# Convolution of a vision tower: two float32r parts in one matmul instead of three bf16 parts in two

**Profile.** One profiled execution on the slowest core, in us unless ns is written; L12 is line 12 of the kernel. 1 busy time (PEld: TensorE's weight loads), 2 busy tenths in 40 slices (PEclk: granted clock), 3 DMA queues, 4 the chain that ended last, 5 costly groups with the idle time before them and its releaser, 6 DMA issues.

```text
span 6841.3 us, 173249 instructions
## 1 busy us (share of the span) xinstructions
PE 6373.3 (93%) x62762; PEld 5056.7 (74%) x62762; DVE 5923.9 (87%) x14883; ACT 5451.6 (80%) x16385; POOL 2923.2 (43%) x5791
## 2 busy tenths in 40 slices
PE   5999999999999999999999999999999999999997
PEld 4777777777777777777777777777777777777774
DVE  6888888888888888888888888888888888888884
ACT  5888888888888888888888888888888888888883
POOL 4444444444444444444444444444444444444441
PEclk9999999999999999999999999999999999999998
DMA  3333333333333333333333333333333333333330
GB/s 98 92 79 86 89 83 81 88 88 80 84 89 85 81 86 88 83 81 89 89 79 84 89 85 81 86 89 81 82 89 88 79 85 88 85 81 87 89 79 6
DMA packets 394353, 569.35 MB, mean 83 GB/s; under 512 B 261027, under 2 KB 338202, under 8 KB 338203
## 3 DMA queue, kind: packets, MB, share of 16 engines
q1 hardware_dynamic: 393499, 558.28, 31.5%
HBM read 487.62 MB, written 70.40 MB: 82 GB/s over the span
## 4 chain that ended last, share of the span: by engine, by line
PE 59%; ACT 29%; DVE 8%; issue 3%; SPq 0%; POOL 0%; DMA 0%; DVEq 0%; POOLq 0%
ACT onehot L458 26%; PE psum L968 18%; PE psum L329 13%; PE psum L330 10%; PE psum L341 8%; PE psum L802 4%; DVE negmx L410 2%; ACT expx L784 2%; DVE mixa L986 1%; PE psum L819 1%; PE psum L820 1%; PE psum L803 1%; DVE onehot L414 1%; DVE qk L789 1%; PE psum L818 1%
## 5 line engine op out<-in xcount | busy, mean ns | idle before, releaser
L458 ACT ACTIVATE onehot<-psum,negmx 128x196 bf16<-128x196 f32 x14592 | 5058.0, 470 | 977.5 <-DVE negmx L410 963.4
L410 DVE TENSOR_REDUCE negmx<-psum 128x2 f32<-128x392 f32 (+1 forms) x8320 | 4280.9, 554 | 201.8 <-PE psum L330 157.9
L329 PE MATMUL psum<-wA,patches 128*128 128x196 bf16 x16384 | 3373.1, 260 | 355.3 <-ACT onehot L458 247.2
L329 PEld LDWEIGHTS psum<-wA,patches 128*128 128x128 bf16 x16384 | 2494.1, 152 | 949.8 <-ACT onehot L458 636.5
L330 PE MATMUL psum<-wB,patches 128*128 128x196 bf16 x16384 | 3172.3, 248 | 0.0
L330 PEld LDWEIGHTS psum<-wB,patches 128*128 128x128 bf16 x16384 | 2568.9, 157 | 171.7 <-issue 170.3
L968 PE MATMUL psum<-wff,xT 128*98 128x384 f32 x4096 | 1540.0, 499 | 18.9 <-DVE mixb L986 12.9
L993 POOL TENSOR_TENSOR outb<-mixa,mixb 98x192 f32<-98x192 f32 x256 | 151.6, 592 | 2220.2 <-DVE mixb L986 1491.5
L968 PEld LDWEIGHTS psum<-wff,xT 128*98 128x98 f32 x4096 | 598.8, 166 | 388.5 <-issue 330.0
L341 PE MATMUL psum<-onehot,fs 128*32 128x196 bf16 x16384 | 630.4, 283 | 0.4 <-ACT onehot L458 0.3
L341 PEld LDWEIGHTS psum<-onehot,fs 128*32 128x32 bf16 x16384 | 517.5, 207 | 69.5 <-ACT onehot L458 0.9
(11 more groups left out here) (165 smaller groups left out, 5989.3 us busy)
## 6 DMA issues: line engine op xcount, KB each, us to landing
patches<-planes_pad SPq DMA_DIRECT2D x4608, 97.5 KB
planes_pad<-xs SPq DMA_DIRECT2D x128, 292.5 KB, 5.1
xin<-in_x SPq DMA_DIRECT2D x128, 192.0 KB, 2.8
out<-outb SPq DMA_DIRECT2D x128, 147.0 KB
planes_pad<-xs SPq DMA_DIRECT2D x128, 97.5 KB, 5.5
wff<-in_expert_wT SPq DMA_DIRECT2D x2, 576.0 KB
wqk<-in_Wq SPq DMA_DIRECT2D x1, 192.0 KB
wqk<-in_Wk SPq DMA_DIRECT2D x1, 192.0 KB
```

The costliest lines, as they stand in the source:

```text
L329: pe.matmul(out, tap_rows[par][:, :, w], wA[:, :], start=True, stop=False, skip_group_check=True)
L410: dve.tensor_reduce(negmx[:, ring(b, k), 0:m], src, AX.X, ALU.max, negate=True).then_inc(max_ready, 1)
L458: hot = act.activation(onehot[:, ring(b, k), t], logits[k % SLOTS][:, t * S:(t + 1) * S], ACT.Exp, bias=negmx[:, ring(b, k), t:t + 1])
```

**Timings so far.**

| what | value |
|---|---|
| median of 3 runs | 6833.38 us (6831.39 to 6838.25) |
| the profiled execution: time, span | 6843.14 us, 6841.3 us |
| TensorE busy | 6373.3 us, 93% of the span |
| VectorE busy | 5923.9 us, 87% |
| ScalarE busy | 5451.6 us, 80% |
| GpSimd busy | 2923.2 us, 43% |
| granted TensorE clock, mean | 0.995 |
| DMA | 569.35 MB, 83 GB/s, the hardware queue 31.5% of 16 engines' span |
| chain that ended last | PE 59%, ACT 29%, DVE 8%, issue 3% |

**Task.**

```python
# x: (128, 3, 128, 128) float32, conv_w: (196, 3, 3, 3), S = 196, D = 192
def tok(img, conv_w, conv_b, score_w, embed_w, embed_b):
    logits = conv_general_dilated(img, conv_w, (1, 1), 'SAME') + conv_b[None, :, None, None]
    labels = argmax(logits, axis=1)                              # one of 196 segments per pixel
    masks = (labels[:, None] == arange(S)[None, :, None, None])
    masked = img[:, None] * masks[:, :, None]
    score = einsum('bschw,c->bshw', masked, score_w)
    attn = softmax(score.reshape(B, S, -1), axis=-1).reshape(score.shape)
    pooled = einsum('bschw,bshw->bsc', masked, attn)
    feats = pooled @ embed_w + embed_b
    return feats * present[..., None]                            # present: the segment has a pixel
h = tok(x, ...)
h = h + linear_attention(layernorm(h))     # causal, 4 heads of 64, over the 196 segments
h = h + mixture_of_experts(layernorm(h))   # 8 experts of 192x192, best 2
```

**Modification.** The image is split in two float32r parts (high, low) and not in three bf16 parts; the twelve planes are high and low, twice. The weights are split in two as well: the first six planes meet the high part of the weights, the other six the low part, all in one tensor wK. So a tile takes one matmul of 110 rows, with patches and weights of type float32r. A tile is now a row of the image (the pixels' columns on the partitions). The score and the features need the image transposed for that: TensorE transposes the three channels, ScalarE copies them from PSUM to xt, and GpSimd's score and features read xt. The patches have one buffer in four blocks of 32 image rows; a block is loaded for the next image as soon as the convolution has read it. The places of some later stages among the groups move.

```diff
-PIECES = 4
+BLOCKS = 4
+BH = H // BLOCKS
+PARTS = 6
...
-    patches = sb("patches", [P, 2, H * PW], BF16)
+    patches = sb("patches", [P, BLOCKS, BH * PW], F32R)
     xin = sb("xin", [P, 2, C, W], F32)
-    xs = sb("xs", [P, 2, 9, PW], BF16)
-    xres = sb("xres", [P, C, W], F32)
+    xt = sb("xt", [P, 2, C, H], F32)
+    xs = sb("xs", [P, 2, PARTS, PW], F32R)
...
-    def sp_patches(sp, n, par):
-        sp.wait_ge(split_done, 2 * n + par + 1)
-        sp.dma_start(pad_v[par][:, 0:9, :], xs[:, par]).then_inc(planes_out[par], 16)
-        sp.dma_start(pad_v[par][:, 9:12, :], xs[:, par, 0:3]).then_inc(planes_out[par], 16)
+    def sp_planes(sp, b):
+        n, par = b // 2, b % 2
+        sp.wait_ge(split_done, b + 1)
+        for s in range(BLOCKS):
+            need(sp, patches_in[s], (b - 1) * (16 * TAPS))
+        sp.dma_start(pad_v[par][:, 0:PARTS, :], xs[:, par].bitcast(F32)).then_inc(planes_out[par], 16)
+        sp.dma_start(pad_v[par][:, PARTS:PLANES, :], xs[:, par].bitcast(F32)).then_inc(planes_out[par], 16)
         sp.wait_ge(planes_out[par], n * 32 + 32)
-        need(sp, image_done, 2 * n + par - 1)
+
+    def sp_block(sp, b, s):
+        par = b % 2
+        if b:
+            last = NG if s == BLOCKS - 1 else (s + 1) * BH // 2
+            sp.wait_ge(logits_ready, (b - 1) * NG + last)
         for j in range(TAPS):
-            off = (j // 3) * PW + j % 3
-            for s in range(PIECES):
-                lo, hi = s * H * PW // PIECES, (s + 1) * H * PW // PIECES
-                sp.dma_start(patches[j:TAPS * PLANES:TAPS, par, lo:hi],
-                             pad_d[par, :, off + lo:off + hi]).then_inc(patches_in[par], 16)
+            off = (j // 3 + s * BH) * PW + j % 3
+            sp.dma_start(patches[j:TAPS * PLANES:TAPS, s].bitcast(F32), pad_d[par, :, off:off + BH * PW]).then_inc(patches_in[s], 16)
...
     def pool_split(pool, n, par):
...
+        X, high, low = xin[:, par], xs[:, par, 0:C, 1:W + 1], xs[:, par, C:PARTS, 1:W + 1]
...
+        step(pool.tensor_tensor(high, X, zeros(C), ALU.add))
+        pool.tensor_tensor(low, X, high, ALU.subtract).then_inc(split_done, 1)
+
+    def pool_score(pool, n, par):
...
+        pool.wait_ge(xt_copied, b + 1)
...
-            w = STARTS[k] + t
-            out = logits[k % SLOTS][:, t * S:(t + 1) * S]
-            pe.matmul(out, tap_rows[par][:, :, w], wA[:, :], start=True, stop=False, skip_group_check=True)
-            mm = pe.matmul(out, tap_rows[par][:, :, w], wB[:, :], start=False, stop=True, skip_group_check=True)
+            h = STARTS[k] + t
+            s, row = h // BH, h % BH * PW
+            if row == 0:
+                pe.wait_ge(patches_in[s], (b + 1) * (16 * TAPS))
+            mm = pe.matmul(logits[k % SLOTS][:, t * S:(t + 1) * S], patches[:, s, row:row + W], wK[:, :],
+                           start=True, stop=True, skip_group_check=True)
...
+    def pe_xt(pe, b, par):
+
+        pe.wait_ge(x_in[par], (b // 2) * 16 + 16)
+        for c in range(C):
+            mm = pe.transpose(tot[:, P + c * H:P + (c + 1) * H], xin[:, par, c], identf[:, :])
+        mm.then_inc(xt_made, 1)
...
+    def act_xt_in(act, b, par):
+        act.wait_ge(xt_made, b + 1)
+        need(act, feats_ready, b - 1)
+        act.copy(xt[:, par].rearrange("p c h -> p (c h)"), tot[:, P:P + C * H]).then_inc(xt_copied, 1)
...
-PE_AT = dict(t2=0, t3=2, total=7, t1=7, top=11, router=18, qk=(12, 16), out=(24, 30), h=32, scores=(35, 39, 42, 45),
-             sums=(53, 54, 55, 56), experts=(20, 25, 31, 36, 41, 46, 51, 56), prep=(12, 22, 34))
+PE_AT = dict(t2=0, t3=2, xt=4, t1=6, total=8, qk=(12, 16), top=17, router=21, out=(24, 30), h=32, scores=(35, 39, 42, 45),
+             sums=(53, 54, 55, 56), experts=(24, 29, 34, 38, 43, 48, 53, 58), prep=(12, 23, 34))
```

More of the change, by code:

```diff
@@ L14 @@
 BF16 = mybir.dt.bfloat16
+F32R = mybir.dt.float32r
 P = 128
@@ L26 @@
 LOGIT_SCALE = 2.0 ** 64
-ONES_PAIR = float(np.array([0x3F803F80], np.uint32).view(np.float32)[0])
 NF = 13
@@ L52 @@
 assert RING >= BATCH + SLOTS
-PE_AT = dict(t2=0, t3=2, total=7, t1=7, top=11, router=18, qk=(12, 16), out=(24, 30), h=32, scores=(35, 39, 42, 45),
-             sums=(53, 54, 55, 56), experts=(20, 25, 31, 36, 41, 46, 51, 56), prep=(12, 22, 34))
[L55 to L58, removed]
+PE_AT = dict(t2=0, t3=2, xt=4, t1=6, total=8, qk=(12, 16), top=17, router=21, out=(24, 30), h=32, scores=(35, 39, 42, 45),
+             sums=(53, 54, 55, 56), experts=(24, 29, 34, 38, 43, 48, 53, 58), prep=(12, 23, 34))
+ACT_AT = dict(ct2=2, xt=5, xt_in=7, ct1=10, router=27, elu=(14, 19), gate=(27, 32), e=30, scores=(38, 41, 45, 49))
+DVE_AT = dict(copy=4, keep=12, pmax=14, negm=21, router1=26, router2=28, elu=(18, 24), gated=(30, 35), h1=37,
+              aggregate=42, y=61, mix=(29, 30, 33, 34, 39, 40, 43, 44, 48, 49, 53, 54, 58, 59, 62, 63), prep=(8, 16, 28, 40))
 def constants():
     keep = np.ones((KROWS, 2), np.float32)
-    q3 = np.array([(r // TAPS) >= 9 for r in range(TAPS * PLANES)] + [False, True])
+    q3 = np.array([(r // TAPS) >= PARTS for r in range(TAPS * PLANES)] + [False, True])
     keep[:, 0] = ~q3
@@ L153, in segment_sums @@
     wsc = sb("wsc", [P, S], F32)
[L154 to L160, removed]
+    wlow = sb("wlow", [P, S], F32)
+    whigh = sb("whigh", [P, S], F32R)
+    wK = sb("wK", [P, S], F32R)
     keep = sb("keep", [P, 2], F32)
@@ L164, in segment_sums @@
     zero = sb("zero", [P, 1], F32)
-    zrow = sb("zrow", [PLANES, PW], BF16)
+    zrow = sb("zrow", [PLANES, PW], F32)
     logits = [psum[:, s] for s in range(SLOTS)]
@@ L176, in segment_sums @@
     pool_init_done = sem("pool_init")
-    ones_even = sem("ones_even")
-    ones_odd = sem("ones_odd")
+    ones_dve = sem("ones_dve")
+    ones_pool = sem("ones_pool")
     conv_w_ready = sem("conv_w_ready")
@@ L183, in segment_sums @@
     planes_out = [sem(f"planes_out{p}") for p in range(2)]
-    patches_in = [sem(f"patches_in{p}") for p in range(2)]
+    patches_in = [sem(f"patches_in{s}") for s in range(BLOCKS)]
+    xt_made = sem("xt_made")
+    xt_copied = sem("xt_copied")
     pool_steps = sem("pool_steps")
@@ L210, in sp_load_x @@
     def sp_load_x(sp, n, par):
-        need(sp, feats_ready, 2 * n + par - 1)
-        sp.dma_start(xin[:, par], x_v[2 * n + par]).then_inc(x_in[par], 16)
-    def sp_patches(sp, n, par):
-        sp.wait_ge(split_done, 2 * n + par + 1)
-        sp.dma_start(pad_v[par][:, 0:9, :], xs[:, par]).then_inc(planes_out[par], 16)
-        sp.dma_start(pad_v[par][:, 9:12, :], xs[:, par, 0:3]).then_inc(planes_out[par], 16)
-        sp.wait_ge(planes_out[par], n * 32 + 32)
-        need(sp, image_done, 2 * n + par - 1)
-        for j in range(TAPS):
-            off = (j // 3) * PW + j % 3
-            for s in range(PIECES):
-                lo, hi = s * H * PW // PIECES, (s + 1) * H * PW // PIECES
-                sp.dma_start(patches[j:TAPS * PLANES:TAPS, par, lo:hi],
-                             pad_d[par, :, off + lo:off + hi]).then_inc(patches_in[par], 16)
+        b = 2 * n + par
+        need(sp, split_done, b - 1)
+        need(sp, xt_copied, b - 1)
+        sp.dma_start(xin[:, par], x_v[b]).then_inc(x_in[par], 16)
+    def sp_planes(sp, b):
[5 more added lines that the diff above has]
+        sp.dma_start(pad_v[par][:, PARTS:PLANES, :], xs[:, par].bitcast(F32)).then_inc(planes_out[par], 16)
+        sp.wait_ge(planes_out[par], n * 32 + 32)
+    def sp_block(sp, b, s):
[3 more added lines that the diff above has]
+            sp.wait_ge(logits_ready, (b - 1) * NG + last)
+        for j in range(TAPS):
+            off = (j // 3 + s * BH) * PW + j % 3
+            sp.dma_start(patches[j:TAPS * PLANES:TAPS, s].bitcast(F32), pad_d[par, :, off:off + BH * PW]).then_inc(patches_in[s], 16)
     def sp_constants(sp):
@@ L246, in sp_start @@
         sp.wait_ge(borders_out, 96)
-        sp.wait_ge(ones_even, 1)
-        sp_patches(sp, 0, 0)
-    POOL_STEPS = 9
+        sp.wait_ge(ones_dve, 2)
+        sp.wait_ge(ones_pool, 2)
+        sp_planes(sp, 0)
+        for s in range(BLOCKS):
+            sp_block(sp, 0, s)
+    POOL_STEPS = 7
     def zeros(m):
@@ L260, in pool_split @@
         step = Steps(pool, pool_steps, b * POOL_STEPS)
-        X = xin[:, par]
-        x1, x2, x3 = (xs[:, par, 3 * q:3 * q + 3, 1:W + 1] for q in range(3))
+        X, high, low = xin[:, par], xs[:, par, 0:C, 1:W + 1], xs[:, par, C:PARTS, 1:W + 1]
         pool.wait_ge(x_in[par], n * 16 + 16)
+        need(pool, planes_out[par], n * 32)
+        step(pool.tensor_tensor(high, X, zeros(C), ALU.add))
+        pool.tensor_tensor(low, X, high, ALU.subtract).then_inc(split_done, 1)
+    def pool_score(pool, n, par):
+        b = 2 * n + par
+        step = Steps(pool, pool_steps, b * POOL_STEPS + 1)
+        pool.wait_ge(xt_copied, b + 1)
         need(pool, e_ready, b - 1)
-        step(pool.tensor_tensor(term[:, :, :], X, scw[:, :].unsqueeze(2).to_broadcast([P, C, W]), ALU.mult))
```

(74 more changed lines are left out.)

**Effect.** Run time went up by 0.69%.

The changed kernel takes 6878.18 us (median of 4 runs, 6876.34 to 6885.44), the kernel before 6832.39 us: a ratio of 1.0069, 95% interval 1.0051 to 1.0086. TensorE issues half the convolution's matmuls, and the time is slightly longer.

The account below looks back on a forecast made before the run. The prediction took VectorE, 46.2 us busy per image, to become the fullest engine; at 94.5% full an image takes 48.9 us, and 128 of them plus 121 us for filling and draining make about 6380 us, range 6230 to 6760.

Parts of the forecast that it names:

- its term for TensorE: TensorE per image: convolution saves 8.1 us, three float32 transposes give back about 0.6, so busy time falls to about 42.1 us.
- The pace of a float32r matmul, estimated at 104 ns: Convolution: each of 128 matmuls per image takes 104 ns, from float32 weight loads; 13.3 us instead of 21.4.
- The alternatives, 165 or 330 ns: Convolution at full float32 pace (0.33 us, 9750 us in all) or half that (0.165 us, nothing gained); slower had chance 0.15.
- The time of about 6880 us: Whole kernel if a convolution matmul takes 0.165 us: nothing gained and transposes leave about 6880 us; slower had chance 0.15.
- The terms for the other engines: Per image: ScalarE gains a copy of about 0.5 us and stands near 43.2; VectorE stays at 46.2, becoming fullest.
- Twice the patch bytes: Patch loading: bytes double, but in four blocks with most of an image's time to land, so no DMA wait expected.
- if VectorE gets as full as TensorE is now (94.5%), an image takes 48.9 us: Whole image: VectorE, fullest at 46.2 us, reaches a 94.5% share, so only part of 7.5 us comes out.
- the forecast's 121 us: Filling and draining: 121 us of the 6841 us span lie outside the 128 images of 52.5 us each.
- the limit that was forecast: VectorE, at 46.2 us per image, becomes the fullest engine in place of TensorE, giving 48.9 us per image.

**Why the prediction was wrong.**

The forecast was 6380 us, from 6832; the change measured 6878.18 us, a ratio of 1.0069 (1.0051 to 1.0086). The outcome lies outside the range and on the other side. An image is told here in four parts, cut by the groups of pixels that VectorE takes its maxima of: groups 0 to 9, 10 to 29, 30 to 58 and 59 to 64; means are over images 10 to 109.

**The main cause: with its work reduced, TensorE no longer held the full clock.** The first step of the forecast that failed is its term for TensorE: the work was to fall from 49.6 to about 42.1 us per image, at the full clock throughout, and that the clock could fall was not considered. Eight images show TensorE busy 48.8 us each. In the changed kernel the granted clock is half (1.2 of 2.4 GHz) for 13.45 us of each 52.32 us image; in the kernel before it was full in every image of the steady stretch. It falls in the stretch in which TensorE has the least to do: the experts of one image are over (VectorE is then at group 62) and those of the next have not begun (group 28), so only the convolution, its sums and small matmuls are left. In groups 59 to 64 and then 0 to 9 the kernel before issued 44 matmuls in 5.00 us and 69 in 5.78 us, the kernel after 34 in 4.71 us and 50 in 5.46 us. In one image the clock fell 3.3 us into groups 10 to 29 and rose again 13.7 us later, when the experts were back. The stretch from group 10 to the fall (start:end, length, busy us of PE, PEld, DVE, ACT and POOL, granted clock, DMA share, GB/s):

```profile
3096.52:3099.78 3.26, 2.43 (x16) 1.75 (x16) 2.56 (x8) 3.26 (x12) 2.11 (x6) 1.00 0.82 243
```

At half clock a convolution matmul in a row takes 214 ns and not 112, and groups 10 to 29 grew from 16.72 to 18.77 us. That 2.05 us is all that the rest of the image had gained (1.98 us: 5.81 to 5.50, 24.71 to 23.34, and 5.00 to 4.71 us).

Three altered kernels show that it is the clock. With 28 convolution matmuls per image simply issued twice, just before and in the stretch of the low clock, the half clock shrank to 3.41 us per image, groups 10 to 29 to 17.28 us, and the kernel took 6724.92 us in one run: more work, 2.2% less time. With 27 issued twice in groups 32 to 58, where the clock is full, groups 10 to 29 stayed at 18.77 us and the time went up to 7148.28 us (one run). And with the second matmul of each tile left out of the kernel before, bf16 and all else as it was, the half clock came as well, 10.58 us per image, and 10.7 us less work on TensorE brought 1.98 us per image (6611.06 us). The Trainium skill, "TensorE: Matmul & The Clock Gate" (section "What's actually happening"), says that the throttled clock is the default and that activity releases it. These traces agree in the direction (0.995 with the work, 0.867 without, 0.955 with some of it back). Its section "HAM oscillation" puts the fall down to idle gaps between bursts of matmuls. Here no long gap preceded it: in the 19 us before one fall no convolution waited longer than 1.0 us for ScalarE.

Two things about the cause stay open. The change also moved the experts to later groups: between the experts of one image and those of the next lie 22.5 us (from group 62 to group 28), where it was 18.1 us before (61 to 23; 18.8 us with half the convolution left out), and no run keeps the old places with the rest of the change, so what the move adds to the fall is not known. And the kernel before with half its convolution left out is 267 us faster than the changed kernel although its clock falls as well; the slower float32r matmuls, the transposes and the moved places together cost that much, and they were not tested apart.

**The pace of a float32r matmul, estimated at 104 ns, was nearly right at the full clock, for matmuls in a row.** The trace has 112 ns for 128 columns of weights and 196 streamed, against 84 ns in bf16. The sum had no term for the first step of a row, which is 196 ns (148 ns in bf16). The estimate was made from the float32 weight loads of the router (80 ns for 98 columns). The alternatives, 165 or 330 ns, did not hold. The time of about 6880 us that was worked out for a pace of 165 ns was met by accident: in a row the matmuls run at 112 ns for three quarters of an image and at 214 ns for the rest. The Trainium skill, same page, section "Weight-path perf modes", says that the faster weight load is off for FP32 inputs, which would fit; no run here separates the load from the streaming.

**The terms for the other engines held.** ScalarE was put at 43.2 us per image and VectorE at 46.2; eight images show 43.0 and 46.5. Twice the patch bytes (1078.59 MB against 569.35 in all) made TensorE wait 14.8 us for patches in the whole run.

**The second step that failed was "if VectorE gets as full as TensorE is now (94.5%), an image takes 48.9 us".** It took a share of the whole image for a limit that would apply all through it. By parts, VectorE is busy 5.46 of 5.46 us in groups 0 to 9, but 14.00 of 18.73 in groups 10 to 29. That VectorE could fill up there was not to be expected: in the kernel before, at full clock, no engine was above 88% in that part (TensorE 14.55, VectorE 13.82 and ScalarE 14.49 us of 16.66). Part of it is a chain of small steps, the router: VectorE waits for ScalarE's exponential and then does seven operations on at most 16 columns in a row before the next maximum. After the change, out of the timeline:

```profile
3113.01 0.21 ACT L960 ACTIVATE re<-rd 98x20 f32<-98x20 f32 x1
...
3113.26 0.17 DVE L968 TENSOR_REDUCE rsum<-re 98x2 f32<-98x16 f32 x1 [1.08 <-ACT re L960]
```

The same wait was 1.00 us before. How long groups 10 to 29 would take with the convolution halved and the clock full, no run shows; with 54 matmuls per image issued twice and 0.89 us of half clock left they took 17.03 us. Taking the 16.72 us of the kernel before for them gives an estimate of both failures: the parts then add up to 50.27 us (5.50, 16.72, 23.34 and 4.71), and 128 of them with the forecast's 121 us to 6556 us. That would have been in the range (6230 to 6760) and about 180 us above the forecast; the other 320 us or so of the miss are by this estimate the clock's, some of them in the first ten images.

**In groups 30 to 58, at full clock, 3.2 us less convolution gave 1.37 us, because TensorE and not VectorE still set most of the length.** (29 groups with four matmuls of 84 ns before and two of 112 ns after: 29 x 0.112 = 3.2.) VectorE is busy 22.73 of 23.05 us there, which looks like the limit that was forecast. But taking 2.2 us of one-hots off VectorE and giving them to ScalarE made the part longer, 23.94 us, and the kernel slower (6937.88 us), while adding 2.9 us of matmuls to TensorE there made it 2.28 us longer. The chain that ended last says the same: in one image, from 5 us into the part to its end, it runs through TensorE's matmuls alone (the experts L985, the convolution L339, and others).

```profile
by line: PE psum L985 37.1%; PE psum L339 32.7%; PE psum L819 11.1%; PE psum L351 10.0%; PE psum L820 3.8%; PE psum L867 2.0%; PE psum L836 1.4%; PE psum L835 1.0%; PE psum L837 1.0%
```

Where the 3.2 us went can be counted from start to start. About 1.0 us of other TensorE work fell into the part that was outside it before (1.4 expert records and 12.7 of the one-hot matmuls per image), and TensorE's waits grew by 0.86 us, from 0.18 to 1.04. What made the part longer when the one-hots were moved to ScalarE stays open.

How much the low clock costs in all is not settled: groups 10 to 29 shrank by 1.49 us with 28 matmuls repeated and by 1.74 us with 54, but no run holds the clock without putting work on TensorE.

**What to carry to other kernels.**

Before you take work off TensorE, look at the stretch of the loop in which it has least to do and ask whether it will still hold its clock: here the mean clock fell from 0.995 to 0.867, the part at the low clock grew by as much as the other parts had gained, and an engine at half clock looked as busy as before (92 and 93%). Read the busy shares by stretch, with the clock beside them, and not over the whole image. A busy share near 100% does not yet make an engine the limit: VectorE was busy 22.73 of 23.05 us in one part, and taking work off it brought nothing. When a change also moves other work, count what moves into each stretch: of 3.2 us saved in that part 1.37 came out. Whether spreading the heavy matmuls more evenly over the loop would have held the clock was not tested here.

**What was not expected of the hardware.**

- The granted clock of TensorE halved although the records before one fall show it busy 4.24 of 4.71 us (groups 59 to 64), 5.09 of 5.46 us (groups 0 to 9) and 2.43 of the 3.26 us from there to the fall, with no wait of its convolution longer than 0.7 us.
- Less work cost time and more work gained it: 28 repeated matmuls per image, 6724.92 us against 6878.18 us.
- A float32r matmul with 128 columns of weights and 196 streamed starts, in a row of them, every 112 ns at 2.4 GHz and every 214 ns at 1.2 GHz; the bf16 one, every 84 ns and every 165 ns (the latter from the kernel before with half its convolution left out).
